# Keys, values and later queries made in steps between the band units of an attention kernel

## The edit

`pre` keeps the table and the first group's queries. The other jobs become steps `hk`, `ka`, `hv`, `vo` (two jobs each, one emptied by ScalarE, one by VectorE) and `qn` (transposed queries of one group of tiles), which use banks 4 and 5 in turn with `c`, `pt` and `pu`. The statistics (`qs`), GpSimd's work on the transposed `Wq` (`wt`), the sum over the feed-forward weights (`ws`) and the store of the projected values (`vw`) are steps as well. `ORDER` is new throughout: before, the keys and values stood ahead of all band units; now `ka7` stands behind `bd18`, `vo7` behind `bd29`, and `c0` behind `bd33` (before: `bd25`). Loads are issued in another order, and regions of SBUF are laid out anew. The new list begins as shown; the rest of it is left out.

```diff
-ha0 hb0 ha1 bd0 bd1 bd2 hb1 bd3 ha2 bd4 bd5 bd6 hb2 bd7 ha3 bd8 bd9 hb3 bd10 bd11 bd12 ha4 bd13 hb4 bd14 rd0 bd15 bd16 ha5 bd17 rd1 hb5 bd18 bd19 rd2 ha6 ms0 bd20 bd21 bd22 rd3 qw0 hb6 bd23 ha7 bd24 bd25 hb7 c0
+qs1 hb0 hk0 qs2 ha0 hb1 bd0 ha1 bd1 qs3 hk1 bd2 bd3 hk2 bd4 hk3 bd5 wt0 ms0 ha2 ka0 hb2 bd6 bd7 ka1 bd8 hb3 ha3 bd9 qn1 bd10 bd11 ka2 bd12 ha4 bd13 ka3 hb4 bd14 ka4 bd15 ka5 bd16 bd17 ka6 bd18 ka7 bd19 ha5 hb5 rd0 qn2 ha6 qn3 bd20 hv0 bd21 hv1 rd1 bd22 hv2 bd23 hv3 hb6 vo0 ws0 hb7 ha7 vo1 rd2 bd24 vo2 bd25 rd3 vo3 bd26 vo4 bd27 vo5 bd28 vo6 bd29 vo7 bd30 bd31 qw0 rd4 ha8 vw0 hb8 ha9 bd32 hb9 bd33 c0
...
-        parts = {"c": (0, 1, 2), "pt": (0, 1), "pu": (2,)}
+        parts = {"c": (0, 1, 2), "pt": (0, 1), "pu": (2,), "hv": (0, 1), "vo": (0, 1), "hk": (0, 1), "ka": (0, 1), "qn": (0,), "qw": (0,)}
...
                 load(wr, "wr", in_r)
+                load_x(0)
+                load(wq, "wq", in_wq)
+                load(wk, "wk", in_wk)
+                load_x(1)
+                load(wqT, "wqT", in_a)
+                load_x(2)
+                load_x(3)
                 load(wv, "wv", in_wv)
-                for g in range(GROUPS):
-                    sp.dma_start(x[:, tiles(g), :], d["x"][:, tiles(g), :]).then_inc(in_x[g], 16)
-                load(wk, "wk", in_wk)
-                load(wqT, "wqT", in_a)
-                load(wq, "wq", in_wq)
                 load(wraw, "wffn", in_ffn)
...
+                def first_of_two(kind):
+                    def step(n):
+                        act.wait_ge(two_done, 2 * two[kind, n] + 1)
+                        evacuate(nc.scalar.copy, kind, n, 0).then_inc(two_act, 1)
+                    return step
+
+                def vw_step(_):
+
+                    act.wait_ge(two_act, all_of("vo"))
+                    act.wait_ge(two_dve, all_of("vo"))
+                    act.dma_start(scratch.rearrange("b n j m -> j (b n) m"), vo).then_inc(vo_out, 16)
+
+                def qn_step(g):
+                    act.wait_ge(qt_done, g + 1)
+                    nc.scalar.copy(qT[:, tiles(g), :], bank4(turn_bank("qn", g, 0))).then_inc(q_out, 1)
...
                 def pre(_):
-                    jobs(JOB_R, JOB_VO)
-                    for g in range(GROUPS):
-                        dve.wait_ge(in_x[g], 16)
-                        statistics(g, ln0_done)
+                    jobs(0, 4)
+                    dve.wait_ge(in_x[0], 16)
+                    statistics(0, ln0_done)
+                    jobs(4, 10)
+                    first_tokens(0)
+                    jobs(10, JOB_Q)
...
-                    pe.wait_ge(act_job, evens(JOB_A))
-                    pe.wait_ge(dve_job, odds(JOB_A))
+                    pe.wait_ge(in_first, 16 * 2)
+                    bank_free(JOB_Q)
+                    transpose_queries(0, 0)
+                    pe.wait_ge(act_job, evens(JOB_Q))
+                    pe.wait_ge(dve_job, odds(JOB_Q))
+                    pe.wait_ge(q_out, 1)
+                    pe.wait_ge(wq_ready, 1)
...
+                def project_context(kind, w, loaded):
+                    def step(n):
+                        pe.wait_ge(in_ctx, 16)
                         pe.wait_ge(loaded, 16)
-                        for g in range(PAIRS):
-                            bank_free(base + g)
-                            nc.tensor.matmul(ps[:, (base + g) % 8, 0:BJ], w[:, P * g:P * g + P], ctxT, start=True, stop=True).then_inc(pe_job, 1)
+                        for i in range(2):
+                            turn_free(turn[(kind, n), i])
+                            k = 2 * n + i
+                            nc.tensor.matmul(ps[:, turn_bank(kind, n, i), 0:BJ], w[:, P * k:P * k + P], ctxT, start=True, stop=True).then_inc(two_done, 1)
+                    return step
...
+                        if kind in ("hv", "vo", "hk", "ka"):
+                            pe.wait_ge((two_act, two_dve)[i], two[kind, t] + 1)
+                            return
```

More of the change, by code:

```diff
@@ L165, in build @@
         hkT = view(cut(RS, PAIRS * BJ), BJ)
+        wqT = view(cut(RS, 1024), D)
+        wk, ctxT, wv = cut(RS, 1024), cut(RS, BJ), cut(RS, 1024)
         hvT = view(cut(RS, PAIRS * BJ), BJ)
-        wk, wv = cut(RS, 1024), cut(RS, 1024)
-        wqT = view(cut(RS, 1024), D)
-        ctxT = cut(RS, BJ)
         at[0] = 0
@@ L219, in build @@
         in_x = [sem(f"in_x{g}") for g in range(GROUPS)]
-        in_r, in_a, in_wq, in_ctx, in_wv, in_wk, in_wo, in_ffn, in_small, in_const, in_mask, in_late, in_experts = (
-            sem(f"in_{n}") for n in ("r", "a", "wq", "ctx", "wv", "wk", "wo", "ffn", "small", "const", "mask", "late", "experts"))
+        in_r, in_a, in_wq, in_ctx, in_wv, in_wk, in_wo, in_ffn, in_small, in_first, in_const, in_mask, in_late, in_experts = (
+            sem(f"in_{n}") for n in ("r", "a", "wq", "ctx", "wv", "wk", "wo", "ffn", "small", "first", "const", "mask", "late", "experts"))
         pe_job, act_job, dve_job = sem("pe_job"), sem("act_job"), sem("dve_job")
+        two_done, two_act, two_dve, qt_done, q_out, mean_done = sem("two_done"), sem("two_act"), sem("two_dve"), sem("qt_done"), sem("q_out"), sem("mean_done")
         const_done, wpart_done, wsum_done, mask_done, quant_done, wqT_ready, wq_ready, hw_ready, vo_out, q_done, ln0_done = (
@@ L254, in build @@
         norms = numbered("ya", "fs", "gs", "rs")
-        parts = {"c": (0, 1, 2), "pt": (0, 1), "pu": (2,)}
+        parts = {"c": (0, 1, 2), "pt": (0, 1), "pu": (2,), "hv": (0, 1), "vo": (0, 1), "hk": (0, 1), "ka": (0, 1), "qn": (0,), "qw": (0,)}
         turns = [(s, i) for s in steps for i in parts.get(s[0], ())]
         turn = {u: k for k, u in enumerate(turns)}
-        JOB_R, JOB_HV, JOB_VO, JOB_HK, JOB_A, JOB_Q, JOBS = 0, 16, 24, 40, 48, 64, 68
+        JOB_Q = 2 * PAIRS
         evens = lambda n: (n + 1) // 2
         odds = lambda n: n // 2
-        SUM_BANK = 5
+        two = numbered("hv", "vo", "hk", "ka")
+        all_of = lambda kind: max(k for (name, n), k in two.items() if name == kind) + 1
+        turn_bank = lambda kind, n, i: 4 + turn[(kind, n), i] % 2
         def same_half(k):
@@ L269, in same_half, with table_half, evacuate @@
             return slice(first, first + 7, 2)
[L271 to L286, removed]
+        def table_half(copy, j):
+            k, i = divmod(j, 2)
+            return copy(hr[:, k, HALF * i:HALF * i + HALF], ps[:, j % 8, 0:HALF])
+        def evacuate(copy, kind, n, i):
+            bank = ps[:, turn_bank(kind, n, i), :]
+            j = 2 * n + i
+            if kind == "hv":
+                return copy(hvT[:, j, :], bank[:, 0:BJ])
+            if kind == "hk":
+                return copy(hkT[:, j, :], bank[:, 0:BJ])
+            if kind == "vo":
+                b, k = divmod(j, 4)
+                return copy(vo[:, b * NH:b * NH + NH, :][:, same_half(k), :], view(bank[0:J, :], D))
+            return copy(keys[:, :, j, :], view(bank[:, 0:BJ], J))
         def s_tile(t):
@@ L326, in load, with load_x @@
                     sp.dma_start(ap, d[name]).then_inc(s, 16)
+                def load_x(g):
+                    sp.dma_start(x[:, tiles(g), :], d["x"][:, tiles(g), :]).then_inc(in_x[g], 16)
                 load(wr, "wr", in_r)
-                load(wv, "wv", in_wv)
-                for g in range(GROUPS):
-                    sp.dma_start(x[:, tiles(g), :], d["x"][:, tiles(g), :]).then_inc(in_x[g], 16)
-                load(wk, "wk", in_wk)
-                load(wqT, "wqT", in_a)
-                load(wq, "wq", in_wq)
+                load_x(0)
[5 more added lines that the diff above has]
+                load_x(3)
+                load(wv, "wv", in_wv)
                 load(wraw, "wffn", in_ffn)
@@ L362, in rd_step @@
                     else:
-                        sp.wait_ge(pe_job, JOB_Q)
+                        for kind, first in (("ka", 0), ("hv", 3), ("vo", 4)):
+                            if t >= first:
+                                sp.wait_ge(two_done, 2 * all_of(kind))
                     for h in range(P // ROWS):
@@ L411, in pre, with first_rstd, qs_step, wt_step @@
                     link(nc.gpsimd.memset(qtok[:, :, 0:1], 1.0))
-                    for g in range(GROUPS):
-                        pool.wait_ge(ln0_done, g + 1)
-                        link(nc.gpsimd.tensor_scalar(ve[:, tiles(g)], mv[:, tiles(g), 1], EPS, None, ALU.add))
-                        nc.gpsimd.tensor_tensor(rstd0[:, tiles(g)], ve[:, tiles(g)], mhalf[:, :], ALU.pow).then_inc(ln0_rstd, 1)
+                    first_rstd(0)
+                    pool.wait_ge(in_wq, 16 * 2)
+                    nc.gpsimd.tensor_tensor(wq, wq, wq0, ALU.subtract).then_inc(wq_ready, 1)
+                def first_rstd(g):
+                    pool.wait_ge(ln0_done, g + 1)
+                    link(nc.gpsimd.tensor_scalar(ve[:, tiles(g)], mv[:, tiles(g), 1], EPS, None, ALU.add))
```

(172 more changed lines are left out.)

2 lines of the change are left out of this document (1 added, 1 removed).

## The computation

```python
def _L0_xattn_ref(q, k, v, ...):             # q = layernorm(x), k = v = context
    head_r = (_pos_emb(rpos) @ Wr).reshape(-1, D_V, N_HEADS)      # the table
    hq = (q @ Wq).reshape(Bq, Lq, D_K, N_HEADS)                    # queries
    hk = (k @ Wk).reshape(Bq, Lk, D_K, N_HEADS)                    # keys
    hv = (v @ Wv).reshape(Bq, Lk, D_V, N_HEADS)                    # values
    attn = einsum('bidn,bjdn->bijn', hq, hk)
    b_full = einsum('bidn,jdn->bijn', hq, head_r)                  # positions
    attn = attn + take_along_axis(b_full, idx[None, :, :, None], axis=2)
    attn = attn + einsum('bjdn,d->bjn', hk, ub_w)[:, None] + (head_r @ vb_w)[idx]
    attn = softmax(attn / sqrt(D_MODEL), axis=2)
    out = einsum('bijn,bjdn->bidn', attn, hv) * sigmoid(q @ head_w)
    out = out.reshape(Bq, Lq, D_V * N_HEADS) @ Wo + residual
    return layernorm(out) * ln_g + ln_b
```

## Where the time went without the edit

| what | value |
|---|---|
| time before, median of 3 runs | 385.46 us (383.94 to 385.56) |
| profiled execution: time / span | 385.06 us / 383.3 us |
| granted TensorE clock, mean over the span | 0.987 |
| TensorE (PE) busy | 359.5 us, 94% of the span |
| VectorE (DVE) busy | 249.1 us, 65% |
| ScalarE (ACT) busy | 245.2 us, 64% |
| GpSimd (POOL) busy | 139.2 us, 36% |
| DMA: HBM read / written | 21.65 MB / 17.73 MB |

### One profiled run, no edit

How to read it: one execution, slowest core, us unless ns; L and a number is a source line. 1 busy time by engine, 2 the same in 40 slices (tenths; PEclk the granted TensorE clock), 3 DMA queues, 4 the chain that set the end, 5 groups by cost and what they waited for, 6 DMA issues and landing times.

```text
span 383.3 us, 10450 instructions
## 1 busy us (share of the span) xinstructions
PE 359.5 (94%) x4042; PEld 269.5 (70%) x4042; DVE 249.1 (65%) x742; ACT 245.2 (64%) x511; POOL 139.2 (36%) x138
## 2 busy tenths in 40 slices
PE   8989798999999999999985898999999999999996
PEld 8687454554556755479544877879888888898795
DVE  1597611556787388899999686856786665364353
ACT  1434466644774576857885897788788777655421
POOL 0081000011675369654887865432711120131000
PEclk9989999999999999999999699999999999999999
DMA  8904445998988667799714000000000000000000
GB/s 273 387 24 118 147 165 188 231 229 238 292 204 176 136 147 161 191 181 198 139 15 205 0 3 0 2 2 0 3 28 2 2 1 0 29 3 0 30 0 29
DMA packets 58228, 40.06 MB, mean 105 GB/s; under 512 B 36692, under 2 KB 55516, under 8 KB 57923
## 3 DMA queue, kind: packets, MB, share of 16 engines
q1 hardware_dynamic: 51480, 34.79, 36.5%
q10 hardware_dynamic: 6699, 4.60, 3.8%
HBM read 21.65 MB, written 17.73 MB: 103 GB/s over the span
## 4 chain that ended last, share of the span: by engine, by line
PE 80%; DVE 11%; ACT 3%; issue 3%; DMA 2%; DVEq 0%; SPq 0%; POOL 0%; ACTq 0%; POOLq 0%
PE ps L1170 15%; PE ps L984 8%; PE ps L1010 8%; PE ps L1048 7%; PE ps L963 4%; PE ps L1153 4%; PE ps L968 4%; PE ps L1032 4%; PE ps L1155 4%; PE ps L1154 3%; PE ps L923 2%; PE ps L916 2%; PE ps L1012 2%; DMA RP<-in_ew 2%; PE ps L1067 2%
## 5 line engine op out<-in xcount | busy, mean ns | idle before, releaser
L1170 PEld LDWEIGHTS ps<-RE,RP 128*128 128x128 f32 x512 | 60.4, 192 | 3.7 <-issue 1.9
L1170 PE MATMUL ps<-RE,RP 128*128 128x128 f32 x512 | 62.1, 276 | 0.2 <-DVE x L889 0.2
L432 POOL TENSOR_TENSOR RS<-RS,mx 128x1232 f32<-128x1232 f32 x16 | 36.0, 2250 | 72.1 <-DVE mx L768 72.1
L668 ACT ACTIVATE RP<-ps,RL 128x512 f32<-128x512 f32 x64 | 43.8, 687 | 28.2 <-PE ps L1155 27.6
L889 DVE SCALAR_TENSOR_TENSOR x<-ps,RL,x 128x128 f32<-128x128 f32 x128 | 36.0, 344 | 31.1 <-PE ps L1170 30.3
L1010 PE MATMUL ps<-keysA,qT 128*128 128x512 f32 (+1 forms) x96 | 43.2, 532 | 1.9 <-DVE RS L762 1.8
L984 PEld LDWEIGHTS ps<-RP 64*32 64x32 f32 x2048 | 25.8, 105 | 26.2 <-issue 21.8
L436 POOL TENSOR_TENSOR RS<-RS,fac 128x1232 f32<-128x1232 f32 x16 | 36.0, 2250 | 20.0 <-DVE fac L778 19.3
L984 PE MATMUL ps<-RP 64*32 64x108 f32 x2048 | 37.4, 258 | 3.3 <-DVE RP L754 2.5
L1048 PEld LDWEIGHTS ps<-outV,RT 128*128 128x128 f32 (+1 forms) x320 | 37.3, 192 | 3.4 <-issue 2.8
L1048 PE MATMUL ps<-outV,RT 128*128 128x128 f32 (+1 forms) x320 | 38.7, 276 | 0.7 <-DVE y L786 0.6
(11 more groups left out here) (152 smaller groups left out, 694.3 us busy)
## 6 DMA issues: line engine op xcount, KB each, us to landing
skew_scratch<-RP SPq DMA_DIRECT2D x64, 216.0 KB, 3.8
RS<-skew_scratch SPq DMA_DIRECT2D x64, 154.0 KB, 4.3
vo_scratch<-RW ACTq DMA_DIRECT2D x1, 2464.0 KB
outV<-vo_scratch SPq DMA_DIRECT2D x4, 576.0 KB, 5.5
x<-in_x SPq DMA_DIRECT2D x4, 256.0 KB, 8.3
RE<-in_ew SPq DMA_DIRECT2D x1, 1024.0 KB, 4.8
RP<-in_ew SPq DMA_DIRECT2D x1, 1024.0 KB, 6.8
out<-x SPq DMA_DIRECT2D x4, 256.0 KB, 2.1
```

The lines of the kernel that those rows point to most:

```text
L432: nc.gpsimd.tensor_tensor(s_heads(t), s_heads(t), wide(mx, t), ALU.subtract).then_inc(sm_sub, 1)
L668: nc.scalar.activation(ehT[:, k, :], ps[:, e1_bank(g, k), :], ACT.Silu, bias=eb1[:, k:k + 1]).then_inc(eh_done, 1)
L1170: last = nc.tensor.matmul(ps[:, e2_bank(g, e), D * k:D * k + D], ehT[:, 2 * e + i, P * k:P * k + P], ew2[:, 2 * e + i, :], start=(i == 0), ...
```

## Measured

The kernel now needs 0.52% less time.

| what | before | after |
|---|---|---|
| time, median of 10 runs each | 385.47 us (383.94 to 387.00) | 382.79 us (381.03 to 383.84) |
| ratio after / before, 95% interval | | 0.9948 (0.9923 to 0.9974) |
| profiled execution: time / span | 385.06 / 383.3 us | 383.52 / 381.6 us |
| TensorE busy | 359.5 us | 359.5 us |
| TensorE idle in the span | 23.8 us | 22.1 us |

A forecast was written before the change was run, and what follows sets the result against it. TensorE was taken to bound the kernel where the change acts, badly fed ahead of the band units: 4.5 + 1.6 + 1.5 - 1.4 - 0.5 = 5.7 us, so 385.5 - 5.7 = 379.8 us, range 374.5 to 385.5 us.

The forecast's parts named there:

- idle time of TensorE in front: Ahead of the band units, windows 18 to 22, 22 to 26 and 41 to 45 us: 4.5 us of TensorE idle time gained.
- 1.6 us of clock: In 26 to 31 us TensorE's clock is granted at 0.68; the lost 1.6 us were taken as gained.
- gaps among the first band units: Three or four TensorE waits there, each for an eviction of 0.39 us and more: 1.5 us gained.
- new wait at the start: Start-up wait behind the table: query copy and first head's eviction, each about 0.69 us, together 1.4 us added.
- waits on the two banks: Waits for the two banks in turn, put at 0.5 us added.
- No cost for the moved matmuls: Keys, values and later queries fill in between band units; no matmul removed, and no cost entered for moving them.
- Little there to lose the gain in: In 60 to 80 us TensorE is busy 19.22 of 20.00: little to lose the gain in, little more to gain.
- the way to a slower kernel: DMA at 0.94 in 60 to 80 us; 56 evictions make thirty bank waits, 9 us, ending at 388 us; slower 0.11.

## Review

### Why the prediction had the direction and the front right, and the size wrong

The forecast was 5.7 us faster: 4.5 us of idle time of TensorE in front, 1.6 us of clock and 1.5 us of gaps among the first band units, less 1.4 us for a new wait at the start and 0.5 us for waits on the two banks. The kernel became 2.7 us faster (ratio 0.9948, 0.9923 to 0.9974). Two terms were missing: what the stretch behind the band units takes back, and what the moved matmuls cost TensorE in pieces.

**The main cause of the small gain.** The change puts the kernel ahead in front of and among the band units, and a stretch behind them, 180 to 220 us, takes about half of it back. TensorE is idle 5.3 us less up to 180 us (10.2 to 4.9 us), and 3.5 us more from 180 to 220 us (6.1 to 9.6 us). There the kernel waits for a load of expert weights that SyncE holds back until the last content scores (`c15`) are made. They end 4.1 us later than before (203.7 against 199.6 us), as the new order puts more softmax and value products (two more `pu` and `pv` steps) ahead of them; with the old order behind the band units they ended at 197.4 us. VectorE works 9.69 of 10 us from 190 to 200 us (9.23 before); the weights land at 211.0 us in place of 206.9 us, ScalarE stands for 4.6 us and TensorE for 3.7 us. These waits are hardly longer than before (4.6 and 3.5 us), but they end 4.1 us later, so what was gained in front is spent ahead of them. With only that load moved forward the changed kernel took 378.53 us, ratio 0.9859 to the kernel before, against 0.9948 with the load where it was: 3.4 us. The change is then worth 4.65 us (383.18 us for the kernel before with the same load moved). That is shown for the new order. In the old order another wait has the same effect: with the old order behind the band units the changed kernel took 382.82 us, and with the load moved as well 382.26 us: TensorE's longest wait, 3.7 us, is then for VectorE.

**Idle time in front, 4.5 us gained: right.** Between 18 and 45 us TensorE is idle 0.06 us in the three windows that the forecast summed (12 us of windows, 4.48 us idle before).

**Gaps among the first band units, 1.5 us: right in kind, larger in size.** Each gap was taken as a wait of TensorE for an eviction. From 45 to 180 us TensorE's idle time falls from 4.2 to 1.7 us.

**The clock, 1.6 us: right for the profiled execution, but not a loss of every run.** The granted clock in 26 to 31 us rose from 0.68 to 1.00. With only the load moved, the kernel before had a profiled execution at 1.00 there, and its first band matmuls started 1.8 us earlier. The times of the kernel before follow the mean granted clock: of its 43 runs beside the experiments the 8 at 0.994 and 0.995 took 382.35 to 382.92 us, as long as the changed kernel's median, and the 35 at a lower clock 383.25 to 386.21 us. The changed kernel's four runs at 0.995 and 0.996 took 381.03 to 382.84 us, its six at a lower clock 382.64 to 383.84 us. So a good part of the 2.7 us between the medians can be a loss of clock that most runs of the kernel before have, and some have not; where in the run each lost it, the times do not say. The change gains more than this clock: with the load moved in both, the four runs of the changed kernel took 378.40 to 380.22 us, and the kernel before 381.74 to 382.50 us in its five runs at 0.994 and more.

**No cost for the moved matmuls: a term that was missing.** The change removes no matmul, and the sum let them cost the same in pieces. TensorE's busy time is 359.5 us in both kernels although 1.6 us of clock came back, as the moved matmuls take longer between band units. The groups of TensorE before (`vo`, then values `hv` and keys `hk` on one line, then `ka`):

```profile
L933 PE MATMUL ps<-RT,RS 64*77 64x128 f32 x128 | 10.8, 308 | 2.4 <-DVE RW L281 1.6 <-DVE RS L278 0.8
L923 PE MATMUL ps<-RS 128*128 128x308 f32 x32 | 8.7, 426 | 0.0
L941 PE MATMUL ps<-RS 64*128 64x308 f32 x32 | 4.4, 425 | 0.6 <-ACT RS L283 0.6
```

After:

```profile
L1006 PE MATMUL ps<-RT,RS 64*77 64x128 f32 x128 | 12.8, 277 | 0.0
L995 PE MATMUL ps<-RS 128*128 128x308 f32 x32 | 10.3, 445 | 0.0
L1017 PE MATMUL ps<-RS 64*128 64x308 f32 x32 | 6.3, 468 | 0.1
```

Their busy time rises by 2.0, 1.6 and 1.9 us with the same number of matmuls. Busy time is a union in which neighbours share overlaps, so the sum is an upper bound. The first group had part of its time at the lower clock; at the full clock (the kernel before with the load moved) it was busy 9.2 us, so cutting it costs up to 3.6 us. In the chain of waits two key products (`ka`) take 0.72 us, 0.36 us each, against 0.28 us each before (4.42 us for 16). As a whole, with the load moved in both, TensorE is busy 358.2 us in the changed kernel and 355.6 us in the kernel before, though 1.7 us of the latter were lost to the clock. Why the pieces take longer was not tried.

**The new wait at the start, 1.4 us: about right.** From 0 to 18 us TensorE is idle 3.2 us against 1.0 us, so 2.2 us more. 0.8 us is a wait for the table's load; the rest is the queries of the first group. In four more profiled kernels with the same front TensorE is idle 2.4 to 2.6 us there, 1.3 to 1.6 us more than with the old front (1.0 to 1.1 us). One of VectorE's four normalizations, usually 0.34 us, took 2.24 us beside GpSimd's subtraction on the query weights, which ran from 11.81 to 14.16 us.

**"Little there to lose the gain in": the step that failed.** It was read from one window, 60 to 80 us, in which TensorE is busy 19.22 of 20.00 us, and stood for the whole rest of the kernel; so the sum put at nothing what a later stretch gives back, and that is 3.5 us. The forty slices of before already had TensorE at 0.5 and 0.8 and the clock at 0.6 behind 200 us, VectorE at 0.8 and more ahead of it. What ends last there did not enter the sum; it is VectorE's work and a load, neither of which a better-fed TensorE makes shorter.

**The waits for the two banks, 0.5 us, did not come, and the way to a slower kernel was not taken.** In the worst case these waits were to cost 9 us. TensorE is idle 0.13 us in all from 18 to 60 us, and the DMA share in 60 to 80 us fell from 0.94 to 0.71.

### What to carry to other kernels

A gain in front reaches the end only if the next stretch lets it through: for every stretch behind the change, read what ends last there, above all loads that are released by the last step of a stage, and VectorE at over 0.9. When a change leaves half of its gain behind, ask which wait holds it now and move that; here one load issued 17 us earlier was worth 3.4 us with the change and 0.7 us, not distinguishable from none, without it. Filling gaps with small pieces of other work is not free: the same matmuls in pieces cost TensorE time. And before a loss of clock in one profile goes into a forecast, see in how many runs it stands.

### What the runs showed of the hardware

**VectorE's tiny instructions stand behind GpSimd's long ones.** An instruction on 128x4 elements (L854) took 0.17 us as a rule and 1.91 us once, and the time of its end is that of a pair of GpSimd subtractions: 195.07 + 1.91 = 196.98 us against 192.50 + 4.46 = 196.96 us. The changed kernel's timeline at VectorE and at GpSimd:

```profile
195.07 1.91 DVE L854 TENSOR_SCALAR inv<-inv 128x4 f32<-128x4 f32 x1
...
192.50 4.46 POOL L450 TENSOR_TENSOR RS<-RS,mx 128x1232 f32<-128x1232 f32 x2 [1.73 <-DVE mx L819]
```

The same is seen with 1.74 and 1.91 us in the chain of the changed kernel with the old order behind the band units, and with the 2.24 us at the start. These waits lie on the VectorE chain that takes the lead back. The kernel before has them too (1.73 us once for an instruction on 128x4 elements), but none on its chain from 186 to 206 us. The Trainium skill, "SBUF — State Buffer", section "SBUF: two separate sides", has the two engines share a pair of ports as an exclusive lock when the VectorE instruction runs in a mode that takes two ports or has two inputs in SBUF, so that the one that comes second "fully blocks". The ends above agree with that. No run here took the GpSimd work away, so how much of the 3.5 us it makes is open.

**A wait costs a second time through the clock.** In the changed kernel TensorE worked 1.09 of 5.00 us from 210 to 215 us; its clock was 0.77 of full in that stretch and 0.55 in the next 5 us, 3.4 us of clock; that is time at the lower level, 1.2 in place of 2.4 GHz. The kernel before lost as much there:

```profile
210.00:215.00 5.00, 3.99 (x18) 3.97 (x19) 4.54 (x15) 4.48 (x12) 4.64 (x3) 0.51 0.00 0
215.00:220.00 5.00, 4.55 (x30) 3.63 (x28) 2.45 (x7) 4.45 (x9) 4.11 (x6) 0.80 0.00 0
```

With the load moved in the changed kernel the clock stayed at 1.00. The span of its profiled execution is 5.0 us shorter (376.6 against 381.6 us); up to 3.4 us of that can be of this kind, beside 2.2 us less idle time from 180 to 220 us.
